# Mask added by VectorE instead of TensorE in a three-layer graph attention kernel

## The chip, the core and the metric

The kernel runs on one core of a Trainium2 chip. Its engines are TensorE (PE in the rows, PEld for its weight loads), VectorE (DVE), ScalarE (ACT), GpSimd (POOL) and SyncE (SP, which here only issues transfers). TensorE writes PSUM, GpSimd works on SBUF alone in this kernel. The metric is the device time of one execution in microseconds, as the median of several runs.

## The reference

The input is `x` of 128 graphs x 128 nodes x 256 features and a boolean adjacency matrix for each graph. Three attention layers and one graph layer follow each other; behind each stands `x = layernorm(x + layer(x))`. An attention layer has 4 heads of 64:

```python
q, k, v = split_heads(x @ Wq), split_heads(x @ Wk), split_heads(x @ Wv)
sim = jnp.einsum('bhid,bhjd->bhij', q, k) * scale
sim = jnp.where(adjacency_mask[:, None, :, :], sim, neg)
attn = jax.nn.softmax(sim, axis=-1)
out = jnp.einsum('bhij,bhjd->bhid', attn, v)
out = out.transpose(0, 2, 1, 3).reshape(x.shape[0], x.shape[1], INNER)
return out @ Wo + bo
```

The graph layer has 8 heads of 32, a masked softmax of the same kind, a gate by cosine similarity, and a division by row sums. The change touches it only in passing.

## The kernel before

**Tiles and streams.** A tile is two graphs (`GB = 2`), so `[128 nodes, 512]` for the features. Two streams, `s = 0` and `s = 1`, each with its own SBUF buffers and four PSUM banks, take tiles in turn. An attention layer has 32 iterations, an iteration two half-steps, one for each stream: 3 x 32 x 2 = 192 half-steps. Then 32 iterations of the graph layer follow.

**A half-step.** Each engine runs an order written out by hand, in functions called `attention`. While stream `s` begins its next tile and ends its present one, the `other` stream is in its softmax. On TensorE a half-step is: the transposes of the new `x` (`transpose_x`, L473), the masked score products of the other stream (`scores`, L490), the products of probabilities and values (`weighted_values`, L518), Q and K projections (`project_qk`), the output projection (`project_out`, L531), the V projection, and the transposes of the other stream's probabilities (`transpose_probs`, L510). In `scores`, two products of an identity with the mask tile (L498, bf16, 512 columns each) start the two PSUM banks, and sixteen small products of Q and K are added to them (L505).

**Around it.** VectorE's half-step is: copy of the transposed probabilities of bank 0 (`pt0`, L927), the low part `xt_lo` of the new x (`split_lo`, L901), two row maxima over PSUM banks (`maxima`, L912), layer-norm statistics (`statistics`, L944), reciprocal and product for bank 0 (`normalise`, L919), the low part `ot_lo` of the attention output (`ot_lo`, L932), `normalise` for bank 1, the copy of K, and the residual sum. Each fp32 projection is three products of high and low parts, which is why the output projection needs both `ot_hi` and `ot_lo`. ScalarE's half-step is: the copy of bank 1's transposed probabilities, `xt_hi`, four exponentials of bank 0 (`exps`, L737) straight from PSUM with their row sums, `ot_hi` (L751), four exponentials of bank 1, Q, the logarithm and exponential for the layer norm's `rstd`, and V. GpSimd makes the mask tile from bytes (`mask_term`, L349), normalises the rows of a finished tile (`norm_rows`, L368, writing `x_new`) and adds the bias to `x` (`add_bias`, L360). SyncE loads and stores tiles; weights of a layer are loaded while the layer before runs.

Every hand-over is a semaphore count: an instruction waits until the counter of its input has reached its iteration (`it + FULL`), and of a buffer that it overwrites until it is freed (`it + FREED`). An engine waits in order, so all that stands behind a waiting instruction waits too.

Of the kernel before, what the change touches and what calls it, by code (L numbers as in the profile page):

```python
# [45 lines left out]
ALU = mybir.AluOpType  # L46
ACT = mybir.ActivationFunctionType
AX_X = mybir.AxisListType.X

P = 128  # L50
STREAMS = 2
GB = 2
# [8 lines left out]
def build(nc, x, adj, attn_w, attn_bo, gcn_w, gcn_cols, gcn_tail, out):  # L61
    B, N, D = x.shape
    LAYERS = attn_w.shape[0]
    H, DH = 4, 64
    GH, DK = 8, 32
    DC = D // P
    NT = B // (GB * STREAMS)
    GF = GB * D
# [8 lines left out]
    with ExitStack() as ctx:  # L77
# [6 lines left out]
        def sems(name):  # L84
            return [sem(f"{name}{s}") for s in range(STREAMS)]
# [7 lines left out]
        ident_bf = sb("ident_bf", [P, P], BF16)  # L93
# [7 lines left out]
        def per_stream(name, shape, dt=F32):  # L101
            return [sb(f"{name}{s}", shape, dt) for s in range(STREAMS)]
# [10 lines left out]
        kt = per_stream("kt", [P, DC, GB * N])  # L113
        v_rows = per_stream("v_rows", [P, GF])
        probs_all = sb("probs_all", [P, STREAMS, GB * H * N])
# [8 lines left out]
        mask_add = per_stream("mask_add", [P, GB, N], BF16)  # L124
        neg_max = per_stream("neg_max", [P, 8])
# [3 lines left out]
        rcp = per_stream("rcp", [P, GB * GH])  # L129
        total = per_stream("total", [P, GB * GH])  # L130
        keep = per_stream("keep", [P, GB, 1])
        bn = per_stream("bn", [P, GB, 6])
        mean_var = per_stream("mean_var", [P, GB, 2])
        log_var = per_stream("log_var", [P, GB])
        rstd = per_stream("rstd", [P, GB])

# [2 lines left out]
        RG = 2  # L139
        probs = [probs_all[:, s].rearrange("p (b h j) -> p b h j", b=GB, h=H) for s in range(STREAMS)]  # L140
# [8 lines left out]
        psum = [ctx.enter_context(nc.psum_tensor(f"psum{s}", [P, 4, 512], F32)) for s in range(STREAMS)]  # L149
        SC0, SC1, WK0, WK1 = range(4)  # L150
# [9 lines left out]
        FREED, FULL = 1, 2  # L160
# [4 lines left out]
        const_ready = sem("const_ready")  # L165
# [6 lines left out]
        mask_ready = sems("mask_ready")  # L172
# [6 lines left out]
        scores_psum = sems("scores_psum")  # L179
        q_ready, k_ready = sems("q_ready"), sems("k_ready")  # L180
        max_ready = [sems(f"max{b}_ready") for b in range(GB)]
        exp_ready = [sems(f"exp{b}_ready") for b in range(GB)]
        rcp_ready = [sems(f"rcp{b}_ready") for b in range(GB)]
        probs_ready = [sems(f"probs{b}_ready") for b in range(GB)]
# [5 lines left out]
        y_ready = sems("y_ready")  # L190
        bn_ready, mv_ready = sems("bn_ready"), sems("mv_ready")
        log_ready, rstd_ready = sems("log_ready"), sems("rstd_ready")
        x_done = sems("x_done")

        graph_raw_loaded = sem("graph_raw_loaded")
# [24 lines left out]
        def credit(eng, *families):  # L220

            for family in families:
                for one in family:
                    eng.sem_inc(one, 1)
# [108 lines left out]

        @block.gpsimd
        def _(pool):
            credit(pool, mask_ready, x_keep_ready, keep_ready, x_done)
            pool.memset(ident[:], 0.0).then_inc(const_ready, 1)
            pool.wait_ge(const_ready, 1)
            pool.affine_select(out=ident[:], in_=ident[:], compare_op=ALU.not_equal, fill=1.0, base=0,
# [9 lines left out]
            def mask_term(it, s):  # L349
                landed, freed = it * 16 + 16, it + FREED  # L350
                pool.compute_val(landed)
                pool.compute_val(freed)
                pool.wait_ge(const_ready, 9)
                pool.wait_ge(mask_loaded[s], landed)
                pool.wait_ge(scores_psum[s], freed)

                pool.tensor_scalar(mask_add[s][:], mask_raw[s], -1.0, MASKED, ALU.add, ALU.mult) \
                    .then_inc(mask_ready[s], 1)

            def add_bias(it, s, layer):  # L360
                pool.wait_ge(bias_loaded, layer * 16 + 16)
# [6 lines left out]
            def norm_rows(it, s):  # L368
                full, unstored = it + FULL, it * 16 + 16
                pool.compute_val(full)  # L370
                pool.compute_val(unstored)
                pool.wait_ge(const_ready, 9)
                pool.wait_ge(rstd_ready[s], full)
                pool.wait_ge(stored[s], unstored)
                for b in range(GB):
                    last = pool.tensor_scalar(x_new[s][:, b * D:(b + 1) * D], y_sum[s][:, b * D:(b + 1) * D],  # L376
                                              mean_var[s][:, b, 0:1], rstd[s][:, b:b + 1], ALU.subtract, ALU.mult)
                last.then_inc(x_done[s], 1)

            def attention(before, now, nxt, next_layer):  # L380

                for s, other, summed in ((0, 1, before), (1, 0, now)):
                    if nxt is not None:
                        mask_term(nxt, s)
                    if summed is not None:
                        norm_rows(summed, other)
                    if nxt is not None:
                        add_bias(nxt, s, next_layer)
# [15 lines left out]
            def graph_masks(t, s):  # L404
                landed, summed, added = t * 16 + (ATTN_ITS * 16 + 16), t + (ATTN_ITS + FREED), t * 2 + FREED
                for count in (landed, summed, added):
                    pool.compute_val(count)
                pool.wait_ge(const_ready, 9)
                pool.wait_ge(mask_loaded[s], landed)
                pool.wait_ge(y_ready[s], summed)  # L410

                pool.tensor_scalar(keep[s][:], mask_raw[s][:, :, 0:1], -1.0, 1.0, ALU.mult, ALU.add) \  # L412
                    .then_inc(keep_ready[s], 1)
                pool.wait_ge(scores_psum[s], ATTN_ITS + FREED)
                pool.wait_ge(g_pair_psum[s], added)

                pool.tensor_scalar(mask_add[s][:], mask_raw[s], -MASKED, 0.0, ALU.mult, ALU.add) \
                    .then_inc(mask_ready[s], 1)
# [14 lines left out]
        def _(pe):  # L433
# [55 lines left out]

            def scores(it, s):  # L490

                pe.wait_ge(mask_ready[s], it + FULL)
                pe.wait_ge(q_ready[s], it + FULL)
                pe.wait_ge(k_ready[s], it + FULL)
                pe.wait_ge(v_ready[s], it + FULL)
                pe.wait_ge(y_ready[s], it + FREED)
                for r in range(RG):
                    pe.matmul(psum[s][:, SC0 + r, :].rearrange("p (c b j) -> p c b j", c=DC, b=GB), ident_bf[:],  # L498
                              mask_add[s][:].unsqueeze(1).to_broadcast([P, DC, GB, N]), start=True, stop=True)
                for c in range(DC):  # L500
                    for b in range(GB):
                        o = (c * GB + b) * N
                        for r in range(RG):
                            rows = slice(r * DH, (r + 1) * DH)
                            last = pe.matmul(psum[s][:, SC0 + r, o:o + N], qt[s][rows, c, b * N:(b + 1) * N],  # L505
                                             kt[s][rows, c, b * N:(b + 1) * N],
                                             start=False, stop=True, skip_group_check=True)
                last.then_inc(scores_psum[s], 1)

            def transpose_probs(it, s):  # L510
# [205 lines left out]
        def _(act):  # L716
# [19 lines left out]

            def exps(it, s, b):  # L737
                act.wait_ge(max_ready[b][s], it + FULL)
                act.wait_ge(pt_psum[b][s], it + FREED)
                for h in range(H):  # L740
                    last = act.activation(probs[s][:, b, h, :], psum[s][:, SC0 + b, h * N:(h + 1) * N], ACT.Exp,  # L741
                                          bias=neg_max[s][:, b * H + h:b * H + h + 1],
                                          accum_out=row_sum[s][:, b, h:h + 1])
                last.then_inc(exp_ready[b][s], 1)
# [150 lines left out]

        @block.vector
        def _(dve):
            credit(dve, xt_lo_ready, *max_ready, *rcp_ready, *probs_ready, pt_ready[0], ot_lo_ready, y_ready, bn_ready,
                   mv_ready, ss_ready, n_ready, k_ready, *gate_ready, gt_ready[0], scale_step, scaled_ready)

            def split_lo(it, s, bank):  # L901
# [9 lines left out]

            def maxima(it, s, b):  # L912
                dve.wait_ge(scores_psum[s], it + FULL)
                dve.wait_ge(exp_ready[b][s], it + FREED)
                dve.tensor_reduce(neg_max[s][:, b * H:(b + 1) * H],  # L915
                                  psum[s][:, SC0 + b, :].rearrange("p (h j) -> p h j", h=H),
                                  AX_X, ALU.max, negate=True).then_inc(max_ready[b][s], 1)

            def normalise(it, s, b):  # L919
                r = rcp[s][:, b * H:(b + 1) * H]  # L920
                dve.wait_ge(exp_ready[b][s], it + FULL)
                dve.reciprocal(r, row_sum[s][:, b, 0:H]).then_inc(rcp_ready[b][s], 1)
                dve.wait_ge(rcp_ready[b][s], it + FULL)
                dve.tensor_tensor(probs[s][:, b], probs[s][:, b], r.unsqueeze(2).to_broadcast([P, H, N]), ALU.mult) \  # L924
                   .then_inc(probs_ready[b][s], 1)

            def pt0(it, s):  # L927
                dve.wait_ge(pt_psum[0][s], it + FULL)
# [266 lines left out]
```

## Time and profile before

| | |
|---|---|
| median of 3 runs | 2947.17 us (2946.56 to 2949.94) |
| profiled execution, its own time | 2952.71 us |
| span from first to last instruction | 2950.9 us |
| mean granted TensorE clock | 0.994 of full speed |
| ScalarE, share busy | 66% |
| GpSimd, share busy | 33% |

The busy shares of TensorE and VectorE stand with the other rows below. A busy share says how much of the span an engine had an instruction in work; it doesn't say whether an engine waited at the one place that matters. For that the chain of waits (what released each piece of work) and the instructions in order of time are read. Times in the timeline rows are microseconds from the start of the span. The attention layers end near 1938 us and the graph layer fills the rest.

### The profile page before, as it was taken

The page shows a single profiled execution, that of the slowest core. Times are in us where ns is not written, and L with a number is a line of the kernel's source. Part 1 is how long each engine was busy: PE and PEld are TensorE (multiplying, and loading weights), DVE is VectorE, ACT ScalarE, POOL GpSimd, SP SyncE. Part 2 cuts the span into 40 slices and gives each one's busy share as a digit, 9 for nine tenths or more (in the row PEclk, how much of TensorE's full clock was granted, in tenths as well). Part 3 has the DMA queues.
Part 4 walks back from the last instruction along what each step waited for, and adds up shares of the span by engine and source line. Part 5 has one row for each costly group of instructions (what it writes and reads, how often), then busy time and mean ns, then how long its engine had stood idle before and what let it go on. Part 6 is the DMA issues. An engine that isn't in the chain of part 4 may idle for free.

```text
span 2950.9 us, 86492 instructions
## 1 busy us (share of the span) xinstructions
PE 2850.6 (97%) x29612; PEld 2563.8 (87%) x29612; DVE 2209.4 (75%) x6169; ACT 1941.1 (66%) x7425; POOL 982.4 (33%) x1037
## 2 busy tenths in 40 slices
PE   8999999999999999999999999979999999999997
PEld 7999999999999999989999999968888888888886
DVE  5777777777777777777777777758888888888887
ACT  4555565555655656556555565548888888888886
POOL 2434434344344343443434434312222212122221
PEclk9999999999999999999999999989999999999998
DMA  2121111212112111121121211211111111111111
GB/s 74 53 60 53 59 54 53 60 55 71 57 53 60 53 56 57 53 78 55 54 60 53 58 55 53 60 38 56 56 52 55 52 53 54 56 56 53 55 52 36
DMA packets 231532, 164.66 MB, mean 56 GB/s; under 512 B 79312, under 2 KB 231504, under 8 KB 231504
## 3 DMA queue, kind: packets, MB, share of 16 engines
q1 hardware_dynamic: 231504, 164.31, 19.0%
q8 instruction: 15, 0.25, 0.0%
q14 instruction: 13, 0.11, 0.0%
HBM read 97.14 MB, written 67.11 MB: 56 GB/s over the span
## 4 chain that ended last, share of the span: by engine, by line
PE 92%; DVE 3%; issue 2%; ACT 2%; DMA 0%; ACTq 0%; DVEq 0%; POOLq 0%; POOL 0%; SPq 0%
PE psum L444 53%; PE psum L505 7%; PE psum L527 7%; PE psum L515 6%; PE psum L629 5%; PE psum L452 3%; PE psum L637 3%; PE psum L498 3%; PE psum L623 2%; PE psum L603 2%; DVE v_rows L1032 2%; DVE xt_lo L903 1%; ACT xt_hi L723 1%; PE psum L659 1%; PE psum L650 1%
## 5 line engine op out<-in xcount | busy, mean ns | idle before, releaser
L376 POOL TENSOR_SCALAR x_new<-y_sum,mean_var,rstd 128x256 f32<-128x256 f32 x512 | 622.9, 1225 | 1274.2 <-issue 1274.2
L741 ACT ACTIVATE probs_all<-psum,neg_max 128x128 f32<-128x128 f32 x1536 | 550.3, 383 | 327.1 <-DVE neg_max L915 327.1
L444 PE MATMUL psum<-xt_hi,w_hi 128*128 128x256 f32 x2304 | 501.6, 299 | 15.9 <-DVE xt_lo L903 11.7
L444 PE MATMUL psum<-xt_lo,w_hi 128*128 128x256 f32 x2304 | 463.8, 282 | 0.0
L444 PE MATMUL psum<-xt_hi,w_lo 128*128 128x256 f32 x2304 | 463.7, 282 | 0.0
L444 PEld LDWEIGHTS psum<-xt_hi,w_hi 128*128 128x128 f32 x2304 | 353.9, 190 | 72.0 <-issue 60.6
L830 ACT ACTIVATE probs_all<-psum,neg_max 128x128 f32<-128x128 f32 x1024 | 368.4, 393 | 2.0 <-DVE neg_max L1039 0.8
L735 ACT ACTIVATE v_rows<-psum 128x512 f32<-128x512 f32 x192 | 115.0, 599 | 384.1 <-PE psum L444 384.1
L444 PEld LDWEIGHTS psum<-xt_lo,w_hi 128*128 128x128 f32 x2304 | 355.6, 189 | 0.0
L444 PEld LDWEIGHTS psum<-xt_hi,w_lo 128*128 128x128 f32 x2304 | 355.2, 188 | 0.0
L903 DVE TENSOR_TENSOR xt_lo<-psum,xt_hi 128x512 fp32r<-128x512 f32 x256 | 176.9, 691 | 222.3 <-ACT xt_hi L723 222.3
L741 ACT ACTIVATION_READ_ACCUMULATOR probs_all<-psum,neg_max 128x1 f32 x1536 | 341.6, 222 | 0.0
L929 DVE COPY probs_t_all<-psum 128x512 f32<-128x512 f32 x192 | 132.7, 691 | 217.0 <-PE psum L515 217.0
L915 DVE TENSOR_REDUCE neg_max<-psum 128x4 f32<-128x512 f32 x384 | 247.2, 685 | 40.2 <-PE psum L505 40.2
L924 DVE TENSOR_TENSOR probs_all<-probs_all,rcp 128x512 f32<-128x512 f32 x384 | 265.7, 692 | 13.2
L1049 DVE SCALAR_TENSOR_TENSOR probs_all<-psum,probs_all 128x128 f32<-128x128 f32 x1024 | 245.1, 284 | 25.6 <-ACT probs_all L830 24.3
L505 PEld LDWEIGHTS psum<-kt,qt 64*128 64x128 f32 x3072 | 186.3, 187 | 81.4 <-issue 81.4
L364 POOL TENSOR_TENSOR x_keep<-stage,bias_rows 128x512 f32<-128x512 f32 x192 | 246.8, 1285 | 13.4 <-DVE y_sum L942 13.2
L830 ACT ACTIVATION_READ_ACCUMULATOR probs_all<-psum,neg_max 128x1 f32 x1024 | 239.0, 233 | 0.0
L412 POOL TENSOR_SCALAR keep<-mask_words 128x2 f32<-128x2 uint8 x64 | 12.3, 191 | 641.1 <-DVE y_sum L1088 641.0
L505 PE MATMUL psum<-kt,qt 64*128 64x128 f32 x3072 | 223.1, 285 | 0.0
L527 PE MATMUL psum<-probs_t_all,v_rows 128*64 128x128 f32 x3072 | 210.1, 279 | 2.1 <-DVE probs_t_all L929 1.4
(98 smaller groups left out, 6399.2 us busy)
## 6 DMA issues: line engine op xcount, KB each, us to landing
x_mid<-x_new SPq DMA_DIRECT2D x192, 256.0 KB, 2.2
stage<-x_mid SPq DMA_DIRECT2D x192, 256.0 KB, 2.7
stage<-in_x SPq DMA_DIRECT2D x64, 256.0 KB, 2.7
x_keep<-x_mid SPq DMA_DIRECT2D x64, 256.0 KB, 2.7
out<-x_new SPq DMA_DIRECT2D x64, 256.0 KB, 2.2
mask_words<-in_adj SPq DMA_DIRECT2D x256, 32.0 KB, 2.3
raw_w<-in_attn_w SPq DMA_DIRECT2D x3, 1024.0 KB, 5.7
raw_w<-in_gcn_w SPq DMA_DIRECT2D x1, 1024.0 KB, 5.9
```

The costliest lines, as they stand in the source:

```text
L364: pool.tensor_tensor(x_keep[s][:].rearrange("p (b f) -> p b f", b=GB), stage[s][:], bias_rows[:].unsqueeze(1).to_broadcast([P, GB, D]), AL ...
L376: last = pool.tensor_scalar(x_new[s][:, b * D:(b + 1) * D], y_sum[s][:, b * D:(b + 1) * D], mean_var[s][:, b, 0:1], rstd[s][:, b:b + 1], A ...
L444: last = pe.matmul(dst, left[a](c), right[b](c), start=(k == 0), stop=(k == n - 1))
L505: last = pe.matmul(psum[s][:, SC0 + r, o:o + N], qt[s][rows, c, b * N:(b + 1) * N], kt[s][rows, c, b * N:(b + 1) * N], start=False, stop=T ...
L515: last = pe.transpose(psum[s][:, WK0 + b, h * N:(h + 1) * N], probs[s][:, b, h, :], ident[:])
L527: last = pe.matmul(psum[s][r * DH:(r + 1) * DH, SC0, o:o + N], v_rows[s][:, v:v + DH], probs_t[s][:, r, c * GB + b, :], start=True, stop=True)
L741: last = act.activation(probs[s][:, b, h, :], psum[s][:, SC0 + b, h * N:(h + 1) * N], ACT.Exp, bias=neg_max[s][:, b * H + h:b * H + h + 1] ...
L830: last = act.activation(probs[s][:, p, i, :], psum[s][:, 2 * p + q, b * N:(b + 1) * N], ACT.Exp, bias=neg_max[s][:, p * 4 + i:p * 4 + i + ...
L903: dve.tensor_tensor(xt[s][LO][:].rearrange("p c n -> p (c n)"), psum[s][:, bank, :], xt[s][HI][:].rearrange("p c n -> p (c n)").bitcast(F3 ...
L915: dve.tensor_reduce(neg_max[s][:, b * H:(b + 1) * H], psum[s][:, SC0 + b, :].rearrange("p (h j) -> p h j", h=H), AX_X, ALU.max, negate=Tru ...
L924: dve.tensor_tensor(probs[s][:, b], probs[s][:, b], r.unsqueeze(2).to_broadcast([P, H, N]), ALU.mult) \
L1049: last = dve.scalar_tensor_tensor(probs[s][:, p, i, :], psum[s][:, 2 * p + q, o:o + N], THRESHOLD, probs[s][:, p, i, :], ALU.is_gt, ALU.mu ...
```

## The change

Five edits, all in the attention layers but for the last:

- TensorE no longer multiplies the mask in; the score products start their banks themselves.
- VectorE's `maxima` first adds the mask to a PSUM bank of scores and writes the sum into `probs` in SBUF, then takes the maximum over that. It now waits for the mask, and for the transposes that last read `probs`.
- ScalarE's exponentials read `probs` in SBUF and write it in place.
- VectorE's `normalise` makes both reciprocals, but the product for bank 1 only; GpSimd makes the product for bank 0, between its mask tile and `norm_rows`.
- GpSimd's `norm_rows` first makes a negated mean, and then adds it where it subtracted the mean before (the graph layer uses this function too). The mask tile is freed by the second maximum instead of by the score products.

```diff
@@ gpsimd @@
-                pool.wait_ge(scores_psum[s], freed)
+                pool.wait_ge(max_ready[1][s], freed)
...
+            def normalise(it, s):
+                pool.wait_ge(rcp_ready[0][s], it + FULL)
+                pool.tensor_tensor(probs[s][:, 0], probs[s][:, 0], rcp[s][:, 0:H].unsqueeze(2).to_broadcast([P, H, N]),
+                                   ALU.mult).then_inc(probs_ready[0][s], 1)
...
+                pool.wait_ge(mv_ready[s], full)
+                pool.tensor_scalar(neg_mean[s][:], mean_var[s][:, :, 0], -1.0, 0.0, ALU.mult, ALU.add) \
+                    .then_inc(neg_mean_ready[s], 1)
...
-                                              mean_var[s][:, b, 0:1], rstd[s][:, b:b + 1], ALU.subtract, ALU.mult)
+                                              neg_mean[s][:, b:b + 1], rstd[s][:, b:b + 1], ALU.add, ALU.mult)
...
-                for s, other, summed in ((0, 1, before), (1, 0, now)):
+                for s, other, ending, summed in ((0, 1, now, before), (1, 0, nxt, now)):
                     if nxt is not None:
                         mask_term(nxt, s)
+                    if ending is not None:
+                        normalise(ending, other)
@@ tensor, scores @@
-                pe.wait_ge(mask_ready[s], it + FULL)
...
-                for r in range(RG):
-                    pe.matmul(psum[s][:, SC0 + r, :].rearrange("p (c b j) -> p c b j", c=DC, b=GB), ident_bf[:],
-                              mask_add[s][:].unsqueeze(1).to_broadcast([P, DC, GB, N]), start=True, stop=True)
...
-                                             kt[s][rows, c, b * N:(b + 1) * N],
-                                             start=False, stop=True, skip_group_check=True)
+                                             kt[s][rows, c, b * N:(b + 1) * N], start=True, stop=True)
@@ scalar, exps @@
-                act.wait_ge(pt_psum[b][s], it + FREED)
                 for h in range(H):
-                    last = act.activation(probs[s][:, b, h, :], psum[s][:, SC0 + b, h * N:(h + 1) * N], ACT.Exp,
+                    last = act.activation(probs[s][:, b, h, :], probs[s][:, b, h, :], ACT.Exp,
@@ vector, maxima and normalise @@
                 dve.wait_ge(scores_psum[s], it + FULL)
+                dve.wait_ge(mask_ready[s], it + FULL)
+                dve.wait_ge(pt_psum[b][s], it + FREED)
+                dve.tensor_tensor(probs_all[:, s, b * GF:(b + 1) * GF].rearrange("p (c f) -> p c f", c=DC),
+                                  psum[s][:, SC0 + b, :].rearrange("p (c f) -> p c f", c=DC),
+                                  mask_add[s][:].rearrange("p b j -> p (b j)").unsqueeze(1).to_broadcast([P, DC, GB * N]),
+                                  ALU.add).then_inc(masked_ready[b][s], 1)
+                dve.wait_ge(masked_ready[b][s], it + FULL)
                 dve.wait_ge(exp_ready[b][s], it + FREED)
-                dve.tensor_reduce(neg_max[s][:, b * H:(b + 1) * H],
-                                  psum[s][:, SC0 + b, :].rearrange("p (h j) -> p h j", h=H),
+                dve.tensor_reduce(neg_max[s][:, b * H:(b + 1) * H], probs[s][:, b],
                                   AX_X, ALU.max, negate=True).then_inc(max_ready[b][s], 1)
...
-                dve.wait_ge(rcp_ready[b][s], it + FULL)
-                dve.tensor_tensor(probs[s][:, b], probs[s][:, b], r.unsqueeze(2).to_broadcast([P, H, N]), ALU.mult) \
-                   .then_inc(probs_ready[b][s], 1)
+                if b == 1:
+                    dve.wait_ge(rcp_ready[b][s], it + FULL)
+                    dve.tensor_tensor(probs[s][:, b], probs[s][:, b], r.unsqueeze(2).to_broadcast([P, H, N]), ALU.mult) \
+                       .then_inc(probs_ready[b][s], 1)
```

VectorE in a half-step of the attention loop, from `xt_lo` to the reciprocal of bank 1, before (`neg_max` are the maxima, `bn` and `mean_var` the statistics, `rcp` the reciprocals):

```order
L903 TENSOR_TENSOR xt_lo<-psum,xt_hi 128x512
L915 TENSOR_REDUCE neg_max<-psum 128x4 x2
L947 BN_STATS bn<-y_sum 128x6 x2
L952 BN_AGGR mean_var<-bn 128x2 x2
L922 RECIPROCAL rcp<-row_sum 128x4
L924 TENSOR_TENSOR probs_all<-probs_all,rcp 128x512
L934 TENSOR_TENSOR ot_lo<-psum,ot_hi 128x512
L922 RECIPROCAL rcp<-row_sum 128x4
```

The same stretch after the change:

```order
L912 TENSOR_TENSOR xt_lo<-psum,xt_hi 128x512
L925 TENSOR_TENSOR probs_all<-psum,mask_add 128x512
L931 TENSOR_REDUCE neg_max<-probs_all 128x4
L925 TENSOR_TENSOR probs_all<-psum,mask_add 128x512
L931 TENSOR_REDUCE neg_max<-probs_all 128x4
L963 BN_STATS bn<-y_sum 128x6 x2
L968 BN_AGGR mean_var<-bn 128x2 x2
L937 RECIPROCAL rcp<-row_sum 128x4
L950 TENSOR_TENSOR ot_lo<-psum,ot_hi 128x512
L937 RECIPROCAL rcp<-row_sum 128x4
```

Two additions have come in ahead of `ot_lo`, one ahead of each maximum, and the product by `rcp` that stood just ahead of `ot_lo` has gone.

GpSimd in a half-step, with `ISA` for a wait or register step, before:

```order
L357 TENSOR_SCALAR mask_add<-mask_words 128x256
L371 ISA
L376 TENSOR_SCALAR x_new<-y_sum,mean_var,rstd 128x256 x2
L361 ISA
L364 TENSOR_TENSOR x_keep<-stage,bias_rows 128x512
```

And after:

```order
L360 TENSOR_SCALAR mask_add<-mask_words 128x256
L365 TENSOR_TENSOR probs_all<-probs_all,rcp 128x512
L379 ISA
L382 TENSOR_SCALAR neg_mean<-mean_var 128x2
L389 TENSOR_SCALAR x_new<-y_sum,neg_mean,rstd 128x256 x2
L369 ISA
L372 TENSOR_TENSOR x_keep<-stage,bias_rows 128x512
```

The bank-0 product and the negated mean stand ahead of `x_new` in the queue. On TensorE the two mask products leave the place between the transposes of `x` and the score products; nothing else moves there.

## Rows read from the trace of the kernel before

**Rows 1.** The page: busy us, share of the span and instructions of each engine.

```profile
PE 2850.6 (97%) x29612; PEld 2563.8 (87%) x29612; DVE 2209.4 (75%) x6169; ACT 1941.1 (66%) x7425; POOL 982.4 (33%) x1037
```

**Rows 2.** Groups by line: out<-in, shapes, count | busy us, mean ns | idle before, releaser.

```profile
L934 DVE TENSOR_TENSOR ot_lo<-psum,ot_hi 128x512 fp32r<-128x512 f32 x192 | 131.2, 683 | 1.4 <-ACT ot_hi L754 1.4
...
L1032 DVE TENSOR_TENSOR v_rows<-psum,bias_rows 128x512 f32<-128x512 f32 x64 | 44.3, 691 | 10.3 <-PE psum L444 6.4
...
L982 DVE CAST w_hi<-raw_w 128x512 fp32r<-128x512 f32 x3 | 1.5, 510 | 0.0
...
L924 DVE TENSOR_TENSOR probs_all<-probs_all,rcp 128x512 f32<-128x512 f32 x384 | 265.7, 692 | 13.2
...
L1027 DVE TENSOR_TENSOR m_rows<-m_rows,square 128x512 f32<-128x512 f32 x64 | 50.1, 783 | 1.4 <-ACT square L819 1.4
...
L723 ACT ACTIVATE xt_hi<-psum 128x512 fp32r<-128x512 f32 x256 | 152.0, 594 | 22.9 <-PE psum L452 22.9
...
L819 ACT ACTIVATE square<-square 128x512 f32<-128x512 f32 x64 | 40.5, 632 | 2.0
...
L364 POOL TENSOR_TENSOR x_keep<-stage,bias_rows 128x512 f32<-128x512 f32 x192 | 246.8, 1285 | 13.4 <-DVE y_sum L942 13.2
```

**Rows 3.** Chain of waits, two half-steps: start us, us, what.

```profile
904.27 0.87 PE psum L515 x8
...
905.58 0.43 PE psum L498 x2
...
911.24 3.08 PE psum L444 x24
914.33 0.87 PE psum L515 x8
...
924.22 0.87 PE psum L515 x8
```

**Rows 4.** Timeline, weight loads: start us, us, engine, line, instruction [idle before <-releaser].

```profile
904.01 0.90 PEld L515 LDWEIGHTS psum<-ident,probs_all 128*128 128x128 f32 x8
...
911.21 0.30 PEld L444 LDWEIGHTS psum<-w_hi,ot_hi 128*128 128x128 f32 x2 [0.22 <-issue]
```

**Rows 5.** Timeline, VectorE, the same stretch.

```profile
906.30 0.69 DVE L903 TENSOR_TENSOR xt_lo<-psum,xt_hi 128x512 fp32r<-128x512 f32 x1 [0.86 <-ACT xt_hi L723]
907.24 1.29 DVE L915 TENSOR_REDUCE neg_max<-psum 128x4 f32<-128x512 f32 x2 [0.25 <-PE psum L505]
908.45 0.74 DVE L947 BATCH_NORM_STATS2 bn<-y_sum 128x6 f32<-128x256 f32 x2
...
909.59 0.18 DVE L922 RECIPROCAL rcp<-row_sum 128x4 f32<-128x4 f32 x1
909.80 0.69 DVE L924 TENSOR_TENSOR probs_all<-probs_all,rcp 128x512 f32<-128x512 f32 x1
910.41 0.68 DVE L934 TENSOR_TENSOR ot_lo<-psum,ot_hi 128x512 fp32r<-128x512 f32 x1
...
917.21 1.29 DVE L915 TENSOR_REDUCE neg_max<-psum 128x4 f32<-128x512 f32 x2 [0.16 <-PE psum L505]
...
920.30 0.68 DVE L934 TENSOR_TENSOR ot_lo<-psum,ot_hi 128x512 fp32r<-128x512 f32 x1
```

**Rows 6.** Timeline, ScalarE, the same stretch.

```profile
908.04 0.37 ACT L741 ACTIVATE probs_all<-psum,neg_max 128x128 f32<-128x128 f32 x1 [1.78 <-DVE neg_max L915]
...
909.44 0.61 ACT L754 ACTIVATE ot_hi<-psum 128x512 fp32r<-128x512 f32 x1
```

**Rows 7.** Timeline, GpSimd, the same stretch.

```profile
912.53 2.43 POOL L376 TENSOR_SCALAR x_new<-y_sum,mean_var,rstd 128x256 f32<-128x256 f32 x2 [5.92 <-issue]
```

**Rows 8.** Stretches: us, PE, PEld, DVE, ACT, POOL busy; clock, DMA, GB/s; then TensorE's timeline.

```profile
2100.00:2900.00 800.00, 758.75 (x9492) 659.38 (x9491) 674.59 (x2696) 652.75 (x2487) 159.67 (x210) 1.00 0.18 54
1925.00:1935.00 10.00, 5.92 (x50) 5.26 (x46) 6.55 (x17) 4.71 (x21) 2.65 (x2) 0.83 0.27 82
...
1928.67 0.53 PE L444 MATMUL psum<-w_hi,ot_hi 128*128 128x256 f32 x2 [2.94 <-DVE ot_lo L934]
```

More of the change, by code:

```diff
@@ L133, in build @@
         mean_var = per_stream("mean_var", [P, GB, 2])
+        neg_mean = per_stream("neg_mean", [P, GB])
         log_var = per_stream("log_var", [P, GB])
@@ L181, in build @@
         max_ready = [sems(f"max{b}_ready") for b in range(GB)]
+        masked_ready = [sems(f"masked{b}_ready") for b in range(GB)]
         exp_ready = [sems(f"exp{b}_ready") for b in range(GB)]
@@ L192, in build @@
         log_ready, rstd_ready = sems("log_ready"), sems("rstd_ready")
+        neg_mean_ready = sems("neg_mean_ready")
         x_done = sems("x_done")
@@ L335, in _ @@
         def _(pool):
-            credit(pool, mask_ready, x_keep_ready, keep_ready, x_done)
+            credit(pool, mask_ready, probs_ready[0], x_keep_ready, keep_ready, neg_mean_ready, x_done)
             pool.memset(ident[:], 0.0).then_inc(const_ready, 1)
@@ L372, in norm_rows @@
                 pool.wait_ge(const_ready, 9)
+                pool.wait_ge(mv_ready[s], full)
+                pool.tensor_scalar(neg_mean[s][:], mean_var[s][:, :, 0], -1.0, 0.0, ALU.mult, ALU.add) \
+                    .then_inc(neg_mean_ready[s], 1)
+                pool.wait_ge(const_ready, 9)
+                pool.wait_ge(neg_mean_ready[s], full)
                 pool.wait_ge(rstd_ready[s], full)
@@ L413, in graph_masks @@
                     .then_inc(keep_ready[s], 1)
-                pool.wait_ge(scores_psum[s], ATTN_ITS + FREED)
+                pool.wait_ge(max_ready[1][s], ATTN_ITS + FREED)
                 pool.wait_ge(g_pair_psum[s], added)
@@ L897, in _ @@
         def _(dve):
-            credit(dve, xt_lo_ready, *max_ready, *rcp_ready, *probs_ready, pt_ready[0], ot_lo_ready, y_ready, bn_ready,
+            credit(dve, xt_lo_ready, *masked_ready, *max_ready, *rcp_ready, probs_ready[1], pt_ready[0], ot_lo_ready, y_ready, bn_ready,
                    mv_ready, ss_ready, n_ready, k_ready, *gate_ready, gt_ready[0], scale_step, scaled_ready)
```

## The prediction

> **What bounds the kernel now.** I read the page first. TensorE is busy for 97% of the span and VectorE for 75% [rows 1], so TensorE looks like the bound; but each share covers the whole program, and the change sits in the attention layers alone. The instructions grouped by line count the place: 192 splits `ot_lo` (L934) [rows 2], so 192 half-steps, one per tile and stream. The chain of waits gives a half-step's length: the transposes of probabilities stand at 904.27, 914.33 and 924.22, 10.06 and 9.89 us apart, mean 9.98 [rows 3]. Every work piece of that chain is TensorE's.
>
> Yet there is a crack. I call T the first weight load of the transposes, 904.01 [rows 4], and the next T is 10.06 later, 914.07. VectorE's split `ot_lo` starts at 910.41 and lasts 0.68 [rows 5]: it ends at 911.09. The first weight load of the output projection stands at 911.21, with 0.22 of idle time ahead of it [rows 4], that is 0.12 behind the split's end. One half-step later the split starts at 920.30 [rows 5]. So it starts at T + 6.40 and T + 6.23, mean 6.315, and TensorE meets its result almost as it arrives. The output projection always follows the split; whatever moves the split later makes the half-step longer by as much.
>
> Why the split stands there: VectorE starts its two row maxima at T + 3.23 and T + 3.14, having waited 0.25 and 0.16 for the score products; behind them come the layer-norm statistics, a reciprocal, the bank-0 normalisation (909.80) and the split [rows 5]. ScalarE is ahead: its `ot_hi` runs from 909.44 for 0.61 [rows 6], done 0.36 before the split.
>
> **The change part by part, in one half-step.**
>
> *Mask products removed.* The chain gives them 0.43 us [rows 3]. Were TensorE alone, the half-step would become 9.98 - 0.43 - about 0.05 of its wait = 9.50. With VectorE in the way the gain is only that the scores are there earlier. VectorE can then go on right behind `xt_lo`, whose start (906.30, T + 2.29) hangs on ScalarE's `xt_hi` and not on the mask. Two VectorE instructions with no wait between them start 0.61 apart (909.80 and 910.41) [rows 5], so the first addition starts at T + 2.90 instead of the mean 3.185: -0.285.
>
> *Mask additions added, maxima moved to SBUF.* The additions read PSUM and a broadcast SBUF tile, the form of the graph layer's L1032, 691 ns [rows 2]. Each maximum now waits for its addition: 0.69 + 0.03 (the reciprocal at 909.59 ends at 909.77, its dependent starts at 909.80) = 0.72 [rows 5]. Addition, maximum, addition, maximum take 0.72 + 0.60 + 0.72 + 0.60 = 2.64, where two maxima took 1.21 (907.24 to 908.45): +1.43. No row has a maximum that reads SBUF. Nearest: an SBUF cast of this size 0.510, an SBUF product 0.692, an in-place SBUF product of the graph layer 0.783 [rows 2]. I take 0.69, the product that runs at the same place; the ends move the two maxima by -0.36 and +0.18 together, and if the additions too ran like the slowest row, by another +0.18.
>
> *Bank-0 normalisation leaves VectorE.* From reciprocal to split was 0.82 (909.59 to 910.41). A reciprocal with no dependent behind it costs 0.10 to 0.18 (its duration, with or without the 0.08 by which neighbours overlap), say 0.14: -0.68. From statistics to reciprocal it was 1.14 (908.45 to 909.59); the exponentials ended about there, and now end well before, so I take 1.07 for a mean of 1.105: -0.035.
>
> *Sum.* Split at 2.90 + 2.64 + 1.07 + 0.14 = T + 6.75, or 6.315 - 0.285 + 1.43 - 0.68 - 0.035 = 6.745. That is +0.43: a half-step of 10.41, in which TensorE stands for 10.41 - 9.50 = 0.9 us.
>
> *Exponentials from SBUF.* They start up to 0.80 after their maximum's start (907.24 to 908.04), so at T + 2.90 + 0.72 + 0.80 = T + 4.42. Four take 1.40 (908.04 to 909.44), `ot_hi` 0.61, the wait 0.03 [rows 5, 6]: T + 6.46, 0.29 before the split. ScalarE instructions of this size take 594 ns from PSUM and 632 from SBUF [rows 2]; +0.04 on each of four leaves 0.13. I cost it at nothing; with more than +0.07 each that cover is gone, and the rest comes on top.
>
> *GpSimd.* It gets the bank-0 product, of L364's shape and kinds, 1285 ns [rows 2]. From the reciprocal (started at T + 6.61) it is ready by T + 8.2; the transposes want it at T + 10.4: cover 2.2 us. Behind it in GpSimd's queue stand a tiny negated mean, `x_new` and `x_keep`. `x_new` started only at 912.53, T + 8.52 [rows 7], after ScalarE's `rstd`, so they lose little; `x_keep` and the mask behind them are read a half-step further on. In the graph layer only the tiny operation is new, beside ScalarE's logarithm and exponential.
>
> *A rule weighed.* For VectorE the rows show no gain from SBUF: 692 ns with SBUF sources against 691 with one in PSUM [rows 2]. The Trainium skill (VectorE: DVE Perf Modes, "The TRN2 errata") gives VectorE a fixed term of 58 cycles from SBUF against 120 from PSUM, and ScalarE 224 against 172. By it, an estimate, each maximum is 0.065 us shorter and each exponential 0.043 longer; the step would grow by 0.30 and the end be near 3006. The pair 692 and 691 speaks against the first half, the pair 594 and 632 for the second.
>
> **Total.** 192 x 0.43 = 83 us. Against the profiled execution's own time of 2952.7 (span 2950.9 and 1.8 around it) that is 3036; the runs' median, 2947.2, lies 5.5 below it, so 3031.
>
> **The rivals.**
> *TensorE stays the bound (faster).* Same place, the output projection. If the split came by T + 5.8, the mask products would be saved whole: 192 x 0.48 = 92, so 2855. For it: TensorE's 97%, and VectorE's work grows by one 0.69 in 10 us. Against: the split would have to come 0.95 before my sum, though both additions stand in a row before it. The time falls as soon as the split is before T + 6.3.
> *ScalarE takes over.* If exponentials from SBUF cost 0.15 more each, `ot_hi` ends 0.31 past my split: +60, 3091. Against: the 38 ns above.
> *GpSimd is late.* Its product would have to last over 3.5 us; at 4 us the excess is 0.5 x 192 = 96: 3127. Against: 1285 ns; for it, a kind of instruction that no row has on these tiles.
> *TensorE's clock falls* in the new gap. In 1925 to 1935 the granted clock is 0.83, and there the engine idled 2.94 us before an output projection. At 1.2 instead of 2.4 GHz the 24 products behind the gap, 3.08 us in the chain [rows 3], double: in a tenth of the half-steps +60, 3090; in all, 3620. Against: over 2100 to 2900 TensorE is busy 758.75 of 800 us, in many short gaps, and the granted clock is 1.00 [rows 8].
>
> **How the numbers follow.** VectorE's row sets the half-step: 78%, its own range 2985 to 3085 (growth 0.20 to 0.72); the outermost ends of the unknown durations, -0.36 and +0.36 on 0.43, give 2961 and 3100. TensorE stays the bound 8%, ScalarE 7%, GpSimd 4%, clock 3%. The range 2985 to 3085 takes in part of ScalarE's and the clock's case and leaves 18 to 20% out. What a measurement of this kernel can tell from no change is about 0.2%, 6 us. Faster: the 8%. Within: 3%, from very short maxima. Slower: 89%.
>
> **What would show it.** TensorE waits for `ot_lo` in nearly every half-step, 150 to 200 us together, at a granted clock of 1.00 in the attention layers; the split at T + 6.7; half-step 10.4; each maximum 0.72 behind its addition and 0.69 long; GpSimd's product under 1.4 us with nobody waiting for it; the graph layer as long as before. A half-step of 9.5 without such waits makes the forecast wrong, a wait at the transposes points to GpSimd, and one of VectorE for `ot_hi` to ScalarE.

## The result and the profile after

The changed kernel takes 3009.08 us (median of 4 runs, 3006.38 to 3009.94), the kernel before 2947.08 (4 runs). The ratio is 1.0204, with a 95% interval of 1.0189 to 1.0218: slower by 62 us, where 84 were forecast (3031). The changed kernel's profiled execution took 3006.38 with a span of 3004.6; the span grew by 53.7, since the profile of before lies above its median and this one below.

The page of the changed kernel, first the engines (answering to [rows 1]), then its groups by line: busy us, mean ns | idle before them, and who ended it.

```profile
PE 2775.3 (92%) x29228; PEld 2531.3 (84%) x29228; DVE 2292.9 (76%) x6361; ACT 1988.1 (66%) x7425; POOL 919.9 (31%) x1485
...
PE 58%; DVE 27%; issue 10%; ACT 4%; DVEq 1%; DMA 0%; ACTq 0%; POOLq 0%; POOL 0%; SPq 0%
...
L365 POOL TENSOR_TENSOR probs_all<-probs_all,rcp 128x512 f32<-128x512 f32 x192 | 199.6, 1039 | 956.3 <-DVE rcp L937 956.3
...
L389 POOL TENSOR_SCALAR x_new<-y_sum,neg_mean,rstd 128x256 f32<-128x256 f32 x512 | 310.4, 613 | 270.3 <-ACT rstd L772 270.3
...
L931 DVE TENSOR_REDUCE neg_max<-probs_all 128x4 f32<-128x512 f32 x384 | 263.5, 686 | 13.3
...
L925 DVE TENSOR_TENSOR probs_all<-psum,mask_add 128x512 f32<-128x512 f32 x384 | 261.2, 680 | 1.2 <-PE psum L516 1.2
```

TensorE fell from 97% to 92% and every other engine is little changed, so no engine looks fuller than before. The second line, the chain that ended last, says what happened. The same line of the kernel before:

```profile
PE 92%; DVE 3%; issue 2%; ACT 2%; DMA 0%; ACTq 0%; DVEq 0%; POOLq 0%; POOL 0%; SPq 0%
```

VectorE's share of the chain went from 3% to 27%, and that of waits that nothing explains ("issue") from 2% to 10%. The waits of TensorE, longest total first (engine, line, what it waited for: us, times, longest):

```profile
PE psum L459 <- DVE ot_lo L950: 130.4, 191, 3.5
PE psum L660 <- ACT probs_t_all L846: 22.7, 64, 0.8
```

191 waits for `ot_lo`, at all half-steps but one. Before there were four, 5.1 us together. One half-step of the changed kernel, VectorE and then the weight loads of TensorE, GpSimd and ScalarE (answering to [rows 4 to 7]; T is 908.48, the next 918.72):

```profile
910.77 0.69 DVE L912 TENSOR_TENSOR xt_lo<-psum,xt_hi 128x512 fp32r<-128x512 f32 x1 [0.86 <-ACT xt_hi L733]
911.38 0.68 DVE L925 TENSOR_TENSOR probs_all<-psum,mask_add 128x512 f32<-128x512 f32 x1
912.09 0.69 DVE L931 TENSOR_REDUCE neg_max<-probs_all 128x4 f32<-128x512 f32 x1
912.69 0.68 DVE L925 TENSOR_TENSOR probs_all<-psum,mask_add 128x512 f32<-128x512 f32 x1
913.41 0.69 DVE L931 TENSOR_REDUCE neg_max<-probs_all 128x4 f32<-128x512 f32 x1
914.01 0.74 DVE L963 BATCH_NORM_STATS2 bn<-y_sum 128x6 f32<-128x256 f32 x2
...
915.02 0.14 DVE L937 RECIPROCAL rcp<-row_sum 128x4 f32<-128x4 f32 x1
915.08 0.66 DVE L950 TENSOR_TENSOR ot_lo<-psum,ot_hi 128x512 fp32r<-128x512 f32 x1
...
908.48 0.90 PEld L525 LDWEIGHTS psum<-ident,probs_all 128*128 128x128 f32 x8
...
914.72 0.30 PEld L459 LDWEIGHTS psum<-xt_hi,w_lo 128*128 128x128 f32 x2
915.86 0.30 PEld L459 LDWEIGHTS psum<-w_hi,ot_hi 128*128 128x128 f32 x2 [0.84 <-issue]
...
918.72 0.90 PEld L525 LDWEIGHTS psum<-ident,probs_all 128*128 128x128 f32 x8
...
915.25 1.04 POOL L365 TENSOR_TENSOR probs_all<-probs_all,rcp 128x512 f32<-128x512 f32 x1 [4.89 <-DVE rcp L937]
...
912.81 0.40 ACT L750 ACTIVATE probs_all<-probs_all,neg_max 128x128 f32<-128x128 f32 x1 [2.08 <-DVE neg_max L931]
...
914.37 0.57 ACT L763 ACTIVATE ot_hi<-psum 128x512 fp32r<-128x512 f32 x1
```

The row reads as it was laid out: the first addition at T + 2.90, addition and maximum 0.71 to 0.72 apart, statistics at T + 5.53, the split at T + 6.60, the output projection's first weight load 0.12 behind the split's end and after 0.84 of idle time. ScalarE's `ot_hi` ends at 914.94, 0.14 before the split. GpSimd's product ends at T + 7.8, 2.4 before it is wanted.

For the mean length of a half-step, the first and the last split of a long stretch and their count are the surest rows. Those of the kernel before:

```profile
L934 DVE TENSOR_TENSOR ot_lo<-psum,ot_hi x161: 680/683/687, 151.8 to 1748.8; 128x512 fp32r<-128x512 f32 x161
```

and of the changed kernel:

```profile
L950 DVE TENSOR_TENSOR ot_lo<-psum,ot_hi x156: 658/660/664, 155.3 to 1747.1; 128x512 fp32r<-128x512 f32 x156
```

1597.0 / 160 = 9.98 us before, 1591.8 / 155 = 10.27 after: +0.29, times 192 is 56 us. The graph layer kept its length: its first and last `v_rows` stand 954.5 us apart before (1967.2 to 2921.7) and 956.8 after (2019.9 to 2976.7). The granted clock is 1.00 in the attention layers of both; for the changed kernel (stretch, busy time of PE, PEld, DVE, ACT and POOL, then clock, DMA share and GB/s):

```profile
100.00:700.00 600.00, 559.31 (x5378) 521.90 (x5375) 447.87 (x939) 363.18 (x1343) 231.79 (x348) 1.00 0.19 56
700.00:1350.00 650.00, 606.14 (x5812) 565.62 (x5811) 483.73 (x1019) 394.78 (x1461) 252.83 (x380) 1.00 0.19 54
1350.00:1900.00 550.00, 514.96 (x4954) 480.65 (x4953) 406.55 (x859) 333.42 (x1232) 213.59 (x322) 1.00 0.20 57
```

### The profile page after: what moved, and what is told of

Its sections match the earlier page's. It is cut to its first block, busy times and chain, and to the rows that moved or that the text cites. A ratio compares the mean times of both kernels' runs of the same rounds, so it can differ in the third digit from the quotient of the medians.

```text
span 3004.6 us, 87068 instructions
## 1 busy us (share of the span) xinstructions
PE 2775.3 (92%) x29228; PEld 2531.3 (84%) x29228; DVE 2292.9 (76%) x6361; ACT 1988.1 (66%) x7425; POOL 919.9 (31%) x1485
## 4 chain that ended last, share of the span: by engine, by line
PE 58%; DVE 27%; issue 10%; ACT 4%; DVEq 1%; DMA 0%; ACTq 0%; POOLq 0%; POOL 0%; SPq 0%
PE psum L459 33%; DVE probs_all L925 9%; PE psum L525 6%; DVE neg_max L931 5%; PE psum L639 5%; DVE bn L963 4%; DVE ot_lo L950 4%; PE psum L516 3%; PE psum L647 3%; ACT xt_hi L733 3%; PE psum L633 2%; PE psum L467 2%; PE psum L613 2%; DVE mean_var L968 2%; DVE v_rows L1048 1%
## 5 line engine op out<-in xcount | busy, mean ns | idle before, releaser
L750 ACT ACTIVATE probs_all<-probs_all,neg_max 128x128 f32<-128x128 f32 x1536 | 596.1, 390 | 403.9 <-DVE neg_max L931 403.9
L365 POOL TENSOR_TENSOR probs_all<-probs_all,rcp 128x512 f32<-128x512 f32 x192 | 199.6, 1039 | 956.3 <-DVE rcp L937 956.3
L389 POOL TENSOR_SCALAR x_new<-y_sum,neg_mean,rstd 128x256 f32<-128x256 f32 x512 | 310.4, 613 | 270.3 <-ACT rstd L772 270.3
L839 ACT ACTIVATE probs_all<-psum,neg_max 128x128 f32<-128x128 f32 x1024 | 365.9, 390 | 2.2 <-DVE neg_max L1055 0.8
L750 ACT ACTIVATION_READ_ACCUMULATOR probs_all<-probs_all,neg_max 128x1 f32 x1536 | 289.1, 188 | 0.0
L459 PE MATMUL psum<-w_hi,ot_hi 128*128 128x256 f32 x768 | 168.1, 300 | 130.4 <-DVE ot_lo L950 130.4
L931 DVE TENSOR_REDUCE neg_max<-probs_all 128x4 f32<-128x512 f32 x384 | 263.5, 686 | 13.3
L925 DVE TENSOR_TENSOR probs_all<-psum,mask_add 128x512 f32<-128x512 f32 x384 | 261.2, 680 | 1.2 <-PE psum L516 1.2
L459 PEld LDWEIGHTS psum<-w_hi,ot_hi 128*128 128x128 f32 x768 | 116.6, 189 | 164.5 <-issue 164.5
L839 ACT ACTIVATION_READ_ACCUMULATOR probs_all<-psum,neg_max 128x1 f32 x1024 | 236.6, 231 | 0.0
```

Source lines behind the costliest of these rows:

```text
L365: pool.tensor_tensor(probs[s][:, 0], probs[s][:, 0], rcp[s][:, 0:H].unsqueeze(2).to_broadcast([P, H, N]), ALU.mult).then_inc(probs_ready[0 ...
L459: last = pe.matmul(dst, left[a](c), right[b](c), start=(k == 0), stop=(k == n - 1))
L750: last = act.activation(probs[s][:, b, h, :], probs[s][:, b, h, :], ACT.Exp, bias=neg_max[s][:, b * H + h:b * H + h + 1], accum_out=row_su ...
L839: last = act.activation(probs[s][:, p, i, :], psum[s][:, 2 * p + q, b * N:(b + 1) * N], ACT.Exp, bias=neg_max[s][:, p * 4 + i:p * 4 + i + ...
L925: dve.tensor_tensor(probs_all[:, s, b * GF:(b + 1) * GF].rearrange("p (c f) -> p c f", c=DC), psum[s][:, SC0 + b, :].rearrange("p (c f) -> ...
L931: dve.tensor_reduce(neg_max[s][:, b * H:(b + 1) * H], probs[s][:, b], AX_X, ALU.max, negate=True).then_inc(max_ready[b][s], 1)
```

## The experiments

All times are medians of 4 runs, and each ratio is to runs of the kernel before that were taken beside them; their medians lie between 2949 and 2952, against the 2947 of the result.

**Put the split where it is wanted.** The changed kernel with two moves:

```diff
@@ vector, attention @@
-                    if summed is not None:
-                        statistics(summed, other)
-                    if ending is not None:
-                        normalise(ending, other, 0)
                     if now is not None:
                         ot_lo(now, s)
+                    if ending is not None:
+                        normalise(ending, other, 0)
+                    if summed is not None:
+                        statistics(summed, other)
@@ scalar, attention @@
-                    if ending is not None:
-                        exps(ending, other, 0)
                     if now is not None:
                         ot_hi(now, s)
+                    if ending is not None:
+                        exps(ending, other, 0)
```

> The changed kernel with VectorE's split ot_lo put right behind the second maximum and ScalarE's ot_hi ahead of the exponentials of bank 0. Theory (VectorE's row ahead of ot_lo sets the half-step): the split then starts near T + 5.5, TensorE wants it by about T + 5.7, so TensorE sets the half-step at about 9.5 us; 3009 - 192 x 0.74 = 2867 us, between 2855 and 2885, and the waits for ot_lo vanish. Rival (the time is lost to the work itself: exponentials from SBUF, GpSimd beside VectorE): it stays over 2990.

Measured 2835.07 us, ratio to the kernel before 0.9608 (0.9592 to 0.9624), 174 us under the changed kernel with the same instructions. The same VectorE stretch, T = 906.67:

```profile
911.60 0.69 DVE L931 TENSOR_REDUCE neg_max<-probs_all 128x4 f32<-128x512 f32 x1
912.20 0.68 DVE L950 TENSOR_TENSOR ot_lo<-psum,ot_hi 128x512 fp32r<-128x512 f32 x1
912.80 0.17 DVE L937 RECIPROCAL rcp<-row_sum 128x4 f32<-128x4 f32 x1
...
912.90 0.31 PEld L459 LDWEIGHTS psum<-xt_hi,w_lo 128*128 128x128 f32 x2
913.14 0.31 PEld L459 LDWEIGHTS psum<-w_hi,ot_hi 128*128 128x128 f32 x2
```

and its splits over a long stretch:

```profile
L950 DVE TENSOR_TENSOR ot_lo<-psum,ot_hi x171: 678/681/682, 153.1 to 1747.6; 128x512 fp32r<-128x512 f32 x171
```

The split starts at T + 5.53 and ends at 912.88; the weight loads go on at their spacing of 0.24 with no gap, and the half-step is 1594.5 / 170 = 9.38. That is also under the lower end of what was expected (2855): TensorE alone needs less than the 9.50 of the prediction.

**The same moves in the kernel before.**

> The kernel before with the same two moves. Theory: TensorE met ot_lo with next to no slack, so only the small wait of about 0.05 us goes: 2937 us. Rival (TensorE alone set the time): 2947. The difference to the changed kernel with the same moves is then the true price of the mask products, 192 x 0.43 = 82 us.

Measured 2904.43, ratio 0.9848 (0.9832 to 0.9864). Neither theory had it: 45 us came off where 10 were expected. Weight loads of this kernel and of the one before show the step that was misread. This kernel:

```profile
909.33 0.30 PEld L444 LDWEIGHTS psum<-xt_hi,w_lo 128*128 128x128 f32 x2
909.57 0.31 PEld L444 LDWEIGHTS psum<-w_hi,ot_hi 128*128 128x128 f32 x2
```

its splits over a long stretch:

```profile
L934 DVE TENSOR_TENSOR ot_lo<-psum,ot_hi x164: 690/691/693, 156.6 to 1746.1; 128x512 fp32r<-128x512 f32 x164
```

The kernel before, two half-steps:

```profile
910.68 0.31 PEld L444 LDWEIGHTS psum<-xt_hi,w_lo 128*128 128x128 f32 x2
911.21 0.30 PEld L444 LDWEIGHTS psum<-w_hi,ot_hi 128*128 128x128 f32 x2 [0.22 <-issue]
...
920.73 0.31 PEld L444 LDWEIGHTS psum<-xt_hi,w_lo 128*128 128x128 f32 x2
921.10 0.30 PEld L444 LDWEIGHTS psum<-w_hi,ot_hi 128*128 128x128 f32 x2
```

Where nothing waits, the pairs stand 0.24 apart; before, this one pair stands 0.53 and 0.37 behind, 0.29 and 0.13 too late, 0.21 in the mean. The half-step is 9.75 with the moves against 9.98: TensorE had waited about 0.23 us in each, while the page showed it busy for 97%. So the kernel before was set by VectorE's row too, all along (that it was VectorE's row and not ScalarE's, GpSimd's product alone shows below). Against the changed kernel with the same moves the difference is 69 us, or 9.75 - 9.38 = 0.37 for a half-step: that is what the mask products are worth when TensorE is the bound, not 0.43.

**How near is ScalarE?** The changed kernel with the statistics alone moved behind `ot_lo`:

> The changed kernel with the layer-norm statistics moved behind ot_lo on VectorE, nothing else. Theory (ScalarE's ot_hi is the next to be late, only 0.11 to 0.14 us ahead of the split): the split waits for ot_hi at T + 6.5, the half-step shrinks by 0.11 only: 2988 us. Rival (VectorE's row alone counts): the split comes at about T + 6.05, 2903 us.

Measured 2993.33, ratio 1.0147 (1.013 to 1.0164), near the 2988 of the theory. The split waits for ScalarE:

```profile
909.80 0.69 DVE L950 TENSOR_TENSOR ot_lo<-psum,ot_hi 128x512 fp32r<-128x512 f32 x1 [0.30 <-ACT ot_hi L763]
```

Then only one of the two moves at a time, VectorE's split behind the second maximum:

> The changed kernel with only VectorE's ot_lo moved right behind the second maximum. Theory: the split then waits for ot_hi behind the four exponentials, at T + 6.5 as with the statistics moved, 2993 us within 6. Rival (ScalarE is not near): 2867 or less, as with both moves.

Measured 2994.44, ratio 1.0154 (1.0137 to 1.0171). And only ScalarE's `ot_hi` ahead of the exponentials of bank 0:

> The changed kernel with only ScalarE's ot_hi moved ahead of the exponentials of bank 0. Theory (VectorE's own row up to the split is the longer of two): nothing is won, 3009 within 6 us. Rival (ScalarE's ot_hi is already as late as the split): faster by more than 6 us.

Measured 3005.06, ratio 1.0187 (1.017 to 1.0204), inside the 6 us. The split in the run with VectorE's move alone:

```profile
908.01 0.69 DVE L931 TENSOR_REDUCE neg_max<-probs_all 128x4 f32<-128x512 f32 x1
909.58 0.69 DVE L950 TENSOR_TENSOR ot_lo<-psum,ot_hi 128x512 fp32r<-128x512 f32 x1 [0.88 <-ACT ot_hi L763]
```

VectorE stands waiting for 0.88 us until `ot_hi` is there, which ScalarE makes behind four exponentials. Two rows of work lead to the split, VectorE's and ScalarE's, and they were 0.1 us apart: moving VectorE's alone brings 15 us, ScalarE's alone 4, which these runs can't tell from nothing, and both together 174.

**The exponentials' source.**

> The changed kernel with the exponentials reading the scores in PSUM; the mask is thereby left out of them. Theory (ScalarE is hidden): no change, 3009 within 6 us, with four exponentials in 1.40 us instead of 1.56. Rival (exponentials from SBUF are part of the cost): 192 x 0.16 = 31 less, 2978.

Measured 3007.19, ratio 1.0192 (1.0175 to 1.0209): no change. Of the first four exponentials and `ot_hi` in this kernel:

```profile
912.31 0.37 ACT L750 ACTIVATE probs_all<-psum,neg_max 128x128 f32<-128x128 f32 x1 [2.08 <-DVE neg_max L931]
...
913.70 0.60 ACT L763 ACTIVATE ot_hi<-psum 128x512 fp32r<-128x512 f32 x1
```

Four take 1.39 us from PSUM; in the changed kernel, from SBUF, they take 1.56 (912.81 to 914.37), 0.04 more each. The difference is real and hidden, since VectorE's row ends later.

**Each part alone, on the kernel before.** First the mask products taken out and nothing put in their place:

> The kernel before without the two mask products; the mask is left out of the scores. Theory (VectorE's row is what follows the scores): the maxima start at T + 2.90 instead of T + 3.19, so the half-step shrinks by 0.29 and not by TensorE's 0.43: 2892 us. Rival (TensorE is the bound): 192 x 0.48 less, 2855.

Measured 2891.13, ratio 0.9807 (0.979 to 0.9824). VectorE then goes on at once behind `xt_lo`, as the sum had it:

```profile
908.49 0.69 DVE L899 TENSOR_TENSOR xt_lo<-psum,xt_hi 128x512 fp32r<-128x512 f32 x1 [0.86 <-ACT xt_hi L719]
909.10 1.28 DVE L911 TENSOR_REDUCE neg_max<-psum 128x4 f32<-128x512 f32 x2
```

The gain, 58 us (0.30 in a half-step), is what VectorE stopped waiting for the scores, not what TensorE saved: TensorE still waits at the hand-over, where its weight loads stand 0.53 apart (912.44 and 912.97). Then GpSimd's product alone:

> The kernel before with GpSimd making the product for bank 0 and nothing else changed. Theory: the split comes about 0.75 us earlier, TensorE's small wait goes, 2937 us. Rival (GpSimd's product is late, or slows VectorE): 2947 or more.

Measured 2907.85, ratio 0.9867 (0.9851 to 0.9884). It gains 41 us, not 10, and ends close to where the two moves ended, 2908 against 2904. Its splits:

```profile
L942 DVE TENSOR_TENSOR ot_lo<-psum,ot_hi x164: 690/692/694, 158.8 to 1748.7; 128x512 fp32r<-128x512 f32 x164
```

The half-step is 1589.9 / 163 = 9.75, as with the two moves, though ScalarE's order is untouched: both edits free TensorE of its hidden wait. This is the same misreading as above, and its second witness.

**GpSimd's part undone in the changed kernel.**

> The changed kernel with the product for bank 0 back on VectorE. Theory: reciprocal to split grows from 0.06 to 0.82, so 192 x 0.76 = 146 more: 3155 us. Rival (GpSimd's product costs as much as it frees): 3009.

Measured 3150.48, ratio 1.0682 (1.0664 to 1.0699): 141 us more for one VectorE product of 0.69 us ahead of the split. Its waits:

```profile
PE psum L457 <- DVE ot_lo L947: 273.5, 192, 4.3
```

The same product, put back behind the split in the kernel with both moves:

> The changed kernel with both moves and the product for bank 0 back on VectorE. Theory: VectorE's half-step has 1.55 us of idle time left in the kernel with both moves (0.41, 0.86 and 0.28), the product needs about 0.7 and now stands behind the split, so TensorE still sets the time: 2835 us within 10. Rival (VectorE's time counts wherever the product stands): as between the changed kernel and its like, up to 140 more.

Measured 2835.02, ratio 0.961 (0.9594 to 0.9626), the same as with GpSimd's product (2835.07). So this product costs 141 us ahead of the split and nothing behind it.

**GpSimd's subtraction.**

> The changed kernel with the row normalisation on GpSimd subtracting the mean again (the negated mean is still made). Each x_new takes 1225 ns again instead of 613 if the subtraction is what is slow. Theory: x_new is hidden in all stages, 3009 within 6 us. Rival (faster x_new gave some of the time back in the attention or the graph layer): 192 x 0.1 or more above, 3028.

Measured 3006.18, ratio 1.0197 (1.018 to 1.0214). `x_new` takes twice as long and nobody notices:

```profile
L389 POOL TENSOR_SCALAR x_new<-y_sum,mean_var,rstd 128x256 f32<-128x256 f32 x512 | 639.5, 1255 | 271.2 <-ACT rstd L772 271.2
```

## Why the prediction was right or wrong

The sign, the place and the mechanism came out as forecast: VectorE's row ahead of `ot_lo` sets the half-step. Two terms of the sum were too large, and the estimate of TensorE's own half-step was wrong. By the steps of the prediction:

- *First addition at T + 2.90.* It stands there (911.38), and the run without mask products, too, goes on 0.61 behind `xt_lo`.
- *Four steps of 2.64.* Measured 2.63 (911.38 to 914.01). The unknown duration, a maximum that reads SBUF, is 686 ns against 685 from PSUM, so the SBUF product was the right neighbour; the ends at 510 and 783 were not reached.
- *Statistics to reciprocal 1.07.* Measured 1.01 (914.01 to 915.02): mis-sized by 0.06. The 1.07 was read in a half-step of before in which the reciprocal started just as the exponentials ended, so it may have held a short wait. The rows speak for it: all of the 0.06 lies between the aggregation of the statistics and the reciprocal, 0.22 there (919.26 to 919.48), 0.16 here (914.86 to 915.02), and 0.16 again in the kernel before with both moves (910.60 to 910.76), where the exponentials end 0.47 ahead of the reciprocal. No run isolates it.
- *Reciprocal to split 0.14.* Measured 0.06 (915.02 to 915.08): mis-sized by 0.08. The overlap with the split is the 0.08 that the prediction counted; the reciprocal itself lasts 0.14 here and not 0.18, so the step is even under the prediction's lower bound of 0.10. Why it is shorter is not shown. These two terms, 0.14 together, are the difference between the growth of 0.43 and the measured 0.29, 27 us in 192 half-steps. The medians missed by only 22 (84 against 62), since the two profiled executions lie 53.7 apart where the medians lie 62 apart.
- *TensorE's own half-step of 9.50, with 0.05 of wait and 0.43 for the mask.* This step failed. The wait was 0.23, the mask is worth 0.37, and TensorE alone runs at 9.38. The profile models the ends of TensorE's products, and the chain of waits seems to count a short wait as part of the product before it (24 products take 3.06 there, and 48 take 5.88 with the two moves, which is 2.94 for 24), so its 0.05 was a lower bound; the spacing of weight loads gives 0.21. It did not enter the sum, only the rival "TensorE stays the bound": that case lies at 2835, not 2855. For the same reason, as it seems, TensorE's total wait, expected at 150 to 200, reads 130.4 in the changed kernel, though the half-step lost 10.27 - 9.38 = 0.89, 171 us in all.
- *ScalarE's cover of 0.29, or 0.13 with 0.04 more for each exponential.* Measured 0.14 from the end of `ot_hi` to the split, 0.11 with the 0.03 of the hand-over that the prediction counted in, and 0.04 more for each exponential it was. That the cover agrees is in part luck: both rows came sooner than laid out, the split by 0.15 and `ot_hi` by 0.13 (the exponentials started at T + 4.33, not 4.42, and `ot_hi` took 0.57, not 0.61), and had only one of them done so, the cover would have been gone or doubled. The Trainium skill (VectorE: DVE Perf Modes, "The TRN2 errata") has ScalarE's fixed term larger from SBUF by 52 cycles, an estimate of 0.043 us: the trace agrees, 0.39 from start to start against 0.35. The Trainium skill's smaller VectorE term on that page for SBUF sources, by which the end would have been near 3006, is not borne out: 686 against 685. That 3006 lies near the measured time is chance, as the difference came from two other terms.
- *GpSimd hidden.* True, with 2.4 us to spare; its product took 1.04 us, not 1.29. *Clock.* TensorE stands for 0.84 us in each half-step and the granted clock stays 1.00.

## What to carry to other kernels

A busy share of 97% doesn't make an engine the bound: compare the spacing of its instructions where it meets another engine with the spacing where nothing waits. When an edit trades work between engines, ask on which side of the hand-over the new instruction stands; one VectorE product cost 141 us ahead of the split and nothing behind it. Two rows of work that end close together have to be shortened together, and taking work off TensorE pays in full only once the order lets it run: the change that lost 2% in its own order belongs to a kernel 3.9% faster than before.

## What the runs showed of the hardware

- GpSimd's two-operation instruction on 128x256 fp32 with two per-partition operands takes 613 ns when it adds the first and 1255 (1225 in the kernel before) when it subtracts it.
- GpSimd's product of 128x512 with a row factor repeated along the last axis takes 1039 ns; its addition of that size with a repeated middle axis took 1285.
- The start-to-start time of ScalarE's 128-column exponentials with row sums is 0.39 from SBUF in both banks, and 0.34 to 0.35 from PSUM.
- From the start of VectorE's reciprocal of 128x4 to the next start it is 0.06 us (915.02 to 915.08 in the changed kernel) to 0.09 (912.80 to 912.89 with both moves) where the next instruction doesn't depend on it, and 0.18 (913.30 to 913.48 with the product back on VectorE) to 0.21 (909.59 to 909.80 in the kernel before) where it does.
- VectorE's row maximum over 128x512 fp32 takes 686 ns from SBUF and 685 from PSUM.
